# A target-attention kernel on eight cores: the softmax flow and the tail rebuilt, ten softmax groups in place of nine, the keys' transfers paced

**Profiler page.** How to read it: one execution, slowest core, us unless ns; L and a number is a source line. 1 busy time by engine, 2 the same in 40 slices (tenths; PEclk the granted TensorE clock), 3 DMA queues, 4 the chain that set the end, 5 groups by cost and what they waited for, 6 DMA issues and landing times.

```text
span 201.5 us, 3743 instructions; the slowest of 8 cores (198.1 to 201.5 us)
## 1 busy us (share of the span) xinstructions
PE 189.5 (94%) x1078; PEld 169.5 (84%) x1078; DVE 182.6 (91%) x529; ACT 177.6 (88%) x462; POOL 13.6 (7%) x17
## 2 busy tenths in 40 slices
PE   7599999999999999999999999999999999998583
PEld 6599998989898989898998989887989798976341
DVE  0569999998779998999999998999999999999996
ACT  2159997989999999989998999979999999997672
POOL 1000000000000000000000000000021003002930
PEclk9999999999999999999999999999999999999998
DMA  5679999995380007400460019100830470008300
GB/s 136 171 237 323 318 349 335 336 349 212 31 261 39 5 3 163 167 3 2 72 262 0 2 14 272 49 0 3 180 153 0 60 271 1 2 3 211 129 0 4
DMA packets 7892, 25.80 MB, mean 128 GB/s; under 512 B 1480, under 2 KB 2240, under 8 KB 7872
## 3 DMA queue, kind: packets, MB, share of 16 engines
q1 hardware_dynamic: 7728, 25.36, 41.4%
q10 hardware_dynamic: 144, 0.20, 0.6%
HBM read 25.40 MB, written 0.16 MB: 127 GB/s over the span
## 4 chain that ended last, share of the span: by engine, by line
DVE 50%; PE 19%; DMA 17%; issue 10%; ACT 2%; SPq 1%; DVEq 0%; ACTq 0%
DVE user_weights L525 14%; DVE hidden_low L542 13%; DMA spread<-probs_dram 11%; PE layer_ps L708 11%; DVE spread L627 10%; PE layer_ps L726 6%; DVE kept_exps L589 3%; DMA first_sb<-first 3%; DMA probs_dram<-probs 2%; DVE probs L613 2%; DVE layer_ps L627 2%; DVE masked_scores L574 2%; SPq L346 1%; PE layer_ps L694 1%; ACT exps L460 1%
## 5 line engine op out<-in xcount | busy, mean ns | idle before, releaser
L708 PE MATMUL layer_ps<-keys,user_weights 128*128 128x200 f32 x512 | 100.1, 340 | 0.1
L428 ACT ACTIVATE hidden<-layer_ps,biases 128x200 f32<-128x200 f32 x256 | 93.5, 509 | 5.8 <-PE layer_ps L708 5.6
L708 PEld LDWEIGHTS layer_ps<-keys,user_weights 128*128 128x128 f32 x512 | 89.1, 193 | 9.7 <-issue 9.0
L542 DVE TENSOR_TENSOR hidden_low<-hidden,hidden_high 128x800 fp32r<-128x800 f32 x64 | 63.3, 988 | 2.5 <-ACT hidden_high L437 2.5
L437 ACT CAST hidden_high<-hidden 128x800 fp32r<-128x800 f32 x62 | 59.2, 956 | 0.4
L525 DVE SCALAR_TENSOR_TENSOR user_weights<-first_sb,key_weights 128x256 f32<-128x256 f32 x128 | 55.5, 477 | 0.4 <-PE layer_ps L708 0.3
L726 PE MATMUL layer_ps<-hidden_high,w_high 128*128 128x400 f32 x128 | 53.0, 414 | 1.0 <-DVE hidden_low L542 0.9
L726 PE MATMUL layer_ps<-hidden_low,w_high 128*128 128x400 f32 x128 | 44.1, 345 | 0.0
L726 PE MATMUL layer_ps<-hidden_high,w_low 128*128 128x400 f32 x128 | 44.1, 344 | 0.0
L443 ACT ACTIVATE hidden<-layer_ps,second_sb 128x400 f32<-128x400 f32 x56 | 38.8, 695 | 1.1 <-PE layer_ps L726 1.0
L627 DVE SCALAR_TENSOR_TENSOR spread<-keys,spread 128x200 f32<-128x200 f32 x88 | 30.0, 379 | 3.3 <-DMA spread<-probs_dram 3.3
(11 more groups left out here) (45 smaller groups left out, 78.0 us busy)
## 6 DMA issues: line engine op xcount, KB each, us to landing
keys<-keys_t SPq DMA_DIRECT2D x15, 800.0 KB, 19.5
spread<-probs_dram SPq DMA_DIRECT2D x28, 400.0 KB, 6.2
keys<-keys_t SPq DMA_DIRECT2D x3, 200.0 KB, 7.4
first_sb<-first SPq DMA_DIRECT2D x1, 576.0 KB, 6.5
mask_int<-mask SPq DMA_DIRECT2D x28, 3.1 KB
probs_dram<-probs SPq DMA_DIRECT2D x28, 3.1 KB
keys<-keys_t ACTq DMA_DIRECT2D x1, 200.0 KB, 6.7
second_sb<-second SPq DMA_DIRECT2D x1, 129.5 KB, 6.5
```

The source lines that it names most:

```text
L428: last = nc.scalar.activation(hidden1[:, b, h, users(s)], layer1_ps[:, ps, h, users(s)], ACT.Relu, bias=biases[:, h, user:user + 1])
L542: nc.vector.tensor_tensor(hidden1_low[:, b], hidden1[:, pair % HIDDEN1_BUFS], hidden1_high[:, b].bitcast(F32), ALU.subtract).then_inc(low1 ...
L708: last = nc.tensor.matmul(layer1_ps[:, ps, h, users(s)], user_weights[:, b, s, h * P:(h + 1) * P], keys[:, pair, users(s)], start=True, st ...
```

**Starting point.**

| | before |
|---|---|
| time, median of 3 runs (lowest to highest) | 203.98 us (202.84 to 205.7) |
| the profiled execution's own time | 203.27 us |
| its span on the slowest core | 201.5 us |
| TensorE, VectorE, ScalarE, GpSimd busy | 94%, 91%, 88%, 7% |
| mean granted TensorE clock of that core | 0.998 |
| chain that ended last, by engine | VectorE 50%, TensorE 19%, DMA 17% |

**Reference program.**

```python
qe = broadcast(query[:, None, :], keys.shape)         # 1024 users, 200 keys, 128 features, fp32
att_in = concatenate([qe, keys, qe - keys, qe * keys], axis=-1)
h = relu(att_in @ W1 + b1)                            # 512 -> 256
h = relu(h @ W2 + b2)                                 # 256 -> 128
scores = where(mask > 0, (h @ W3 + b3)[..., 0], -10000.0)
probs = softmax(scores, axis=-1) * (mask > 0)
denom = probs.sum(axis=-1, keepdims=True)
probs = where(denom > 0, probs / maximum(denom, 1e-12), 0)
user_interest = einsum('bn,bnd->bd', probs, keys)
```

**Patch.**

- The ten groups are (4, 4, 8, 8, 8, 8, 8, 8, 4, 4) pairs; scores have two PSUM banks, and masked scores are overwritten there.
- The fill and the scaled probabilities are gone. The kept exponentials are spread unscaled, with their two inverses in the same row, and each group's sums are multiplied by the inverses at the end (`normalise`). `first_rows` is smaller, and `key_weights` moves from PSUM to SBUF.
- The exponentials of a group are issued one step later. The second layer's output is taken out by VectorE for the first 16 pairs, not 8.
- Of the keys, 11 chunks are issued ahead; after that two chunks follow each spread.
- The last two pairs skip the split and run layer 2 in whole fp32. ScalarE sums seven pairs at the end, on products that GpSimd makes four ahead of and three behind the last inverses. TensorE spreads the ninth group ahead of the last scores, and the last group's inverses behind its exponentials.

```diff
-GROUPS = (8, 8, 8, 8, 8, 8, 8, 4, 4)
+GROUPS = (4, 4, 8, 8, 8, 8, 8, 8, 4, 4)
...
-LAG_TOP = 8
+LAG_SCORE_HURRIED = 6
+LAG_MASKED = 5
+LAG_HIDE = 8
+LAG_EXPS = 9
 LAG_SUMS = 9
-LAG_PROBS = 10
 LAG_POOL = 13
-LAG_SCORE_HURRIED = 6
-HURRIED_LAG = {LAG_TOP: 7, LAG_SUMS: 8, LAG_PROBS: 8, LAG_POOL: 12}
+HURRIED_LAG = {LAG_HIDE: 7, LAG_EXPS: 8, LAG_SUMS: 8, LAG_POOL: 12}
 HURRIED_GROUPS = 2
-LAG_LATE_EXPS = 9
...
+POOLED_BY_ACT = 7
+SUMMED_BETWEEN = 2
+MADE_BEFORE = 4
+EARLY_HIDDEN2_BY_DVE = 16
...
 WARM_HEAD = 8
-WARM_SCORE = 3
-WARM_SPREAD = 4
+WARM_SPREAD = 9
...
-MASK_BUFS = 2
-KEEP_BUFS = 2
+SCORE_BUFS = 2
+MASK_BUFS = 3
+MASKED_BUFS = 2
 SPREAD_BUFS = 2
...
+CHUNKS_BEFORE_SPREADS = 11
+CHUNKS_PER_SPREAD = 2
...
-    EARLY_BY_ACT = range(GROUP_START[FIRST_HURRIED] - 2, GROUP_START[FIRST_HURRIED])
-    LATE_BY_ACT = range(FIRST_PAIR_BY_PE - GROUPS[FIRST_BY_PE - 1] - 2, FIRST_PAIR_BY_PE)
-    BY_ACT = (*EARLY_BY_ACT, *LATE_BY_ACT)
+    BY_ACT = range(FIRST_PAIR_BY_PE - POOLED_BY_ACT, FIRST_PAIR_BY_PE)
...
     SCORE_STEP = {p: p + (LAG_SCORE if GROUP_OF[p] < FIRST_HURRIED else LAG_SCORE_HURRIED)
-                  for p in range(QUADRANTS - 1, N_PAIRS, QUADRANTS)}
...
-    LATE_KEEP_STEP = {FIRST_BY_PE: N_PAIRS + 1, FIRST_BY_PE + 1: N_PAIRS + 3}
-    LATE_PROBS_STEP = {FIRST_BY_PE: N_PAIRS + 5, FIRST_BY_PE + 1: N_PAIRS + 6}
-    HIGH_STEP = {p: p + LAG_SPLIT1 for p in (0, N_PAIRS - 2)}
+                  for p in range(QUADRANTS - 1, N_PAIRS - 1, QUADRANTS)}
+    BEFORE_SCORES = range(FIRST_PAIR_BY_PE, FIRST_PAIR_BY_PE + 2)
+    AFTER_TOP = range(FIRST_PAIR_BY_PE + 2, GROUP_START[-1])
+    LATE_MASKED_STEP = {FIRST_BY_PE: N_PAIRS - 1, FIRST_BY_PE + 1: N_PAIRS}
+    LATE_HIDE_STEP = {FIRST_BY_PE: N_PAIRS + 2}
+    LATE_SUMS_STEP = {FIRST_BY_PE: N_PAIRS + 3}
+    HIGH_STEP = {p: p + LAG_SPLIT1 for p in (0,)}
     SPLIT_AT_ONCE = N_PAIRS - 4
-    HIDDEN2_BY_ACT = tuple(range(HIDDEN2_BUFS, N_PAIRS))
-    STEPS = max(*POOL_STEP.values(), *LATE_PROBS_STEP.values(), GROUP_LAST[-1] + LAG_LATE_EXPS) + 1
-    EARLY_PAIRS = LATE_BY_ACT[0]
+    WHOLE = (N_PAIRS - 2, N_PAIRS - 1)
+    SPLIT = [p for p in range(N_PAIRS) if p not in WHOLE]
+    HIDDEN2_BY_ACT = tuple(p for p in range(EARLY_HIDDEN2_BY_DVE, N_PAIRS)
+                           if p not in ALSO_BY_DVE)
+    STEPS = max(*POOL_STEP.values(), N_PAIRS + LAG_LAYER2) + 1
+    EARLY_PAIRS = GROUP_START[FIRST_BY_PE - 1]
...
-        first_rows = sb("first_rows", [P, QUADRANTS, P])
+        first_rows = sb("first_rows", [P, P])
...
         keys = sb("keys", [P, N_PAIRS, W])
+        key_weights = sb("key_weights", [P, H1])
...
         spread_done = sem("spread_done")
+        inverse_spread = sem("inverse_spread")
+        normalised = sem("normalised")
...
             g = GROUP_OF[pair]
             at = pair - GROUP_START[g]
-            return spread[:, g % SPREAD_BUFS, at * W:(at + 1) * W]
+            return spread[:, g % SPREAD_BUFS, at * ROW:at * ROW + W]
+        def inverses_of(g):
+            if g == N_GROUPS - 1:
+                return layer1_ps[:, :, :, 0:2].rearrange("p a h n -> p (a h) n")
+            if g == FIRST_BY_PE:
+                return layer1_ps[:, :, :, W:ROW].rearrange("p a h n -> p (a h) n")
+            rows = spread[:, g % SPREAD_BUFS, 0:GROUPS[g] * ROW]
+            return rows.rearrange("p (a n) -> p a n", n=ROW)[:, :, W:ROW]
...
+                sp.wait_ge(kept_written, 16 * QUADRANTS * (g + 1))
+                wait(sp, normalised, g - SPREAD_BUFS + 1)
...
                     load_mask(c - FIRST_CHUNKS + 1)
             for g in range(N_GROUPS):
+                if g < FIRST_BY_PE:
+                    spread_by_dma(g)
+                first_chunk = CHUNKS_BEFORE_SPREADS + g * CHUNKS_PER_SPREAD
+                for c in range(first_chunk, min(first_chunk + CHUNKS_PER_SPREAD, len(CHUNKS))):
+                    load_keys(c)
                 if g + MASK_BUFS < N_GROUPS:
                     load_mask(g + MASK_BUFS)
-                if g < FIRST_BY_PE:
-                    spread_by_dma(g)
...
                                         ).then_inc(products_done, 1)
-            for t in range(STEPS):
-                for pair in due(PRODUCT_STEP, t):
-                    products(pair)
+            pool.wait_ge(inverse_done, FIRST_BY_PE + 1)
+            wait_pooled(pool, BY_ACT[0] - 1)
+            for pair in BY_ACT[:MADE_BEFORE]:
+                products(pair)
+            pool.wait_ge(inverse_done, N_GROUPS)
+            for pair in BY_ACT[MADE_BEFORE:]:
+                products(pair)
...
                                          ).then_inc(exps_done, 1)
             for t in range(STEPS):
+                for g in groups_at(t, LAG_EXPS):
+                    exponentials(g)
                 for pair in pairs_at(t, LAG_SPLIT1):
-                    if pair < SPLIT_AT_ONCE and pair not in HIGH_STEP:
+                    if pair < SPLIT_AT_ONCE and pair not in HIGH_STEP and pair in SPLIT:
                         high1(pair)
                 for pair in pairs_at(t, LAG_HIDDEN1):
                     hidden_layer1(pair)
                 for pair in pairs_at(t, LAG_HIDDEN1):
-                    if pair >= SPLIT_AT_ONCE and pair not in HIGH_STEP:
+                    if pair >= SPLIT_AT_ONCE and pair not in HIGH_STEP and pair in SPLIT:
...
                 for pair in pairs_at(t, LAG_HIDDEN2):
                     if pair in HIDDEN2_BY_ACT:
                         hidden_layer2(pair)
-            for pair in SUMMED_AFTER:
+                for g in due(LATE_HIDE_STEP, t):
+                    exponentials(g)
+            for pair in BY_ACT[:SUMMED_BETWEEN]:
+                sum_products(pair)
+            exponentials(N_GROUPS - 1)
+            for pair in BY_ACT[SUMMED_BETWEEN:]:
                 sum_products(pair)
...
@@ -551,44 +565,38 @@
                 nc.vector.tensor_scalar(hidden2[:, b], layer2_ps[:, pair % LAYER2_BUFS, 0:W], b2_sb[:, 0:1], 0.0,
                                         ALU.add, ALU.max).then_inc(hidden2_by_dve, 1)
-            def make_keep(g):
+            def find_masked(g):
                 dve.wait_ge(mask_loaded[g % MASK_BUFS], 16 * QUADRANTS * (g // MASK_BUFS + 1))
-                wait(dve, kept_done, g - KEEP_BUFS + 1)
-                nc.vector.tensor_scalar(keep[:, g % KEEP_BUFS], mask_int[:, g % MASK_BUFS], 0.0, None, ALU.is_gt
-                                        ).then_inc(keep_done, 1)
-            def make_fill(g):
-                dve.wait_ge(keep_done, g + 1)
-                wait(dve, exps_done, 2 * (g - 1))
+                wait(dve, masked_hidden, g - MASKED_BUFS + 1)
+                nc.vector.tensor_scalar(masked[:, g % MASKED_BUFS], mask_int[:, g % MASK_BUFS], 0.0, None, ALU.is_le
+                                        ).then_inc(masked_done, 1)
+            def hide_masked(g):
+                dve.wait_ge(scores_done, (GROUP_LAST[g] + 1) // QUADRANTS)
+                dve.wait_ge(masked_done, g + 1)
                 if g == 0:
                     dve.wait_ge(masked_score_ready, 1)
-                nc.vector.tensor_scalar(masked_scores[:, g % 2].rearrange("p s n -> p (s n)"), keep[:, g % KEEP_BUFS],
-                                        0.0, masked_score[:, 0:1], ALU.mult, ALU.add).then_inc(fill_done, 1)
-            def read_scores(g):
-                dve.wait_ge(scores_done, (GROUP_LAST[g] + 1) // QUADRANTS)
-                dve.wait_ge(fill_done, g + 1)
-                nc.vector.copy_predicated(masked_scores[:, g % 2].rearrange("p s n -> p (s n)"),
-                                          keep[:, g % KEEP_BUFS].bitcast(I32), score_ps[:, 0:W]
-                                          ).then_inc(scores_read, 1)
+                nc.vector.copy_predicated(score_ps[:, g % SCORE_BUFS, 0:W], masked[:, g % MASKED_BUFS].bitcast(I32),
+                                          masked_score[:, 0:1].to_broadcast([P, W])).then_inc(masked_hidden, 1)
             def find_top(g):
-                dve.wait_ge(scores_read, g + 1)
-                nc.vector.tensor_reduce(minus_top[:, g % 2], masked_scores[:, g % 2], AX_X, ALU.max, negate=True
+                dve.wait_ge(masked_hidden, g + 1)
+                scores = score_ps[:, g % SCORE_BUFS, 0:W].rearrange("p (s n) -> p s n", s=2)
+                nc.vector.tensor_reduce(minus_top[:, g % 2], scores, AX_X, ALU.max, negate=True
                                         ).then_inc(minus_top_done, 1)
             def sums(g):
-                wait(dve, probs_done, g)
+                if g >= 2:
+                    dve.wait_ge(kept_written, 16 * QUADRANTS * (g - 1))
                 for s in range(2):
                     dve.wait_ge(exps_done, 2 * g + s + 1)
                     last = nc.vector.scalar_tensor_tensor(
-                        out=kept_exps[:, s], in0=exps[:, g % 2, s], scalar=1.0, in1=keep[:, g % KEEP_BUFS, users(s)],
-                        op0=ALU.mult, op1=ALU.mult, accum_out=kept_sum[:, s:s + 1])
```

(157 more changed lines are left out.)

67 lines of the change are left out of this document (19 added, 48 removed).

**Predicted.** TensorE was taken to set the loop's pace, VectorE close behind, so only the tail could gain: 2.2 us up to the last hiding plus 1 to 1.5 behind it, 3.4 in all, giving 200.6 us, range 198.2 to 203.6.

**Outcome.** The kernel now needs 2.6% less time.

The kernel takes 198.69 us (median of 4 runs, 197.96 to 199.16) against 203.41 us for the kernel before, measured beside it (median of 4, 202.61 to 205.7): the ratio is 0.9738, with a 95% interval of 0.9688 to 0.9788. The profiled execution took 198.51 us; its span on the slowest core is 196.6 us (201.5 before).

A forecast was written before the change was run, and what follows sets the result against it.

The forecast's parts named there:

- The loop is worth nothing: Loop from about 10 us: TensorE sets the pace, so relieving VectorE and pacing key transfers gain nothing; VectorE absorbs one added softmax round.
- The last hiding of masked scores 2.2 us earlier: Tail: VectorE's last overwriting of masked scores moves from 190.67 to about 188.5 us, as no scaling stands ahead of it.
- One to 1.5 us more behind it: Tail after the last hiding: shorter sums, no scaling and earlier pooling, half given back, leave a gain of 1 to 1.5 us.
- The wait for GpSimd's last three products: Tail end: three products, about 1.07 us each, then ScalarE's sums; with three small normalisations it gives back half the gain there.
- The unsplit pairs gain the casts' latency: Tail, last two pairs without a split: they gain only the casts' latency, counted inside the 1 to 1.5 us.
- The feared loss of 0.9 us in each group: Loop: VectorE loses 0.9 us in each of nine groups to later exponentials, adding 8 us, about 208.6; slower had chance 0.07.
- the likeliest case, within 2%: Whole kernel: a time within 2% of the kernel before, chance 0.55, against 0.38 for faster by over 2%.
- both terms: Tail: the last hiding of masked scores 2.2 us earlier, and 1 to 1.5 us more behind it; 3.4 in all.

**Why the prediction was right about the place and wrong about the size.**

**The main cause.** The tail, from the end of the last layer-1 matmul to the issue of the last store, fell from 21.28 to 15.37 us (means of eight cores), and the loop ahead of it stayed at 168.9 us. The main cause is that GpSimd's products hardly run any more beside VectorE's softmax work: with the products cut to 2 columns and nothing else changed, the tail of the kernel before fell by 4.1 us, the greatest single price that a run shows. The changed kernel escapes most of it: in its tail one sum of that work is still slowed, 0.56 us for 0.35. Several parts bring that about together. With the waits that order its products taken out, its tail grew by 1.5 us; with the last two pairs split again (into a high and a low part, ahead of layer 2) by 1.3; with the scaling of the kept exponentials by their inverses put back by 1.2 us or more. Those three make 4.0 of 5.9, as far as they can be added, which no run shows. The other 1.9 us was not measured by itself; fewer products by GpSimd in the tail (seven, where the kernel before had eight) and two more pairs pooled ahead of the last sums lie in it. Moving the products alone does not do it: in the kernel before, nine products held back until the last softmax group but one was scaled left the ratio at 1.0002. The last scaling then ended 0.65 us sooner, and from there to the last store it took 1.1 us more, with TensorE's last spreads at a lower granted clock after an idle wait.

**The loop is worth nothing: right in its sum.** The prediction had TensorE set the pace there and VectorE absorb the new group. The loop took 168.9 us before and after, and with groups, pacing and second-layer outputs set back the kernel stayed as fast (0.9717 against 0.9738, each against the kernel before beside it, well inside the intervals). But VectorE only just absorbs it: TensorE lost 0.45 us from 40 to 80 us, and with the scaling put back the loop grew by 2.2 us. That the scaling's removal was worth nothing in the loop holds with the groups of the kernel before (170.7 us without it, 171.0 with it, in runs made side by side), not with the new groups and outputs.

**The last hiding of masked scores 2.2 us earlier: the step that failed.** This is the VectorE copy with which the last group's softmax begins; the prediction had it wait for the scaling of the group before, 1.86 us beside GpSimd's products, and put it 2.2 us earlier without that scaling, behind TensorE's spread of four pairs. Counted from the last layer-1 matmul it came 3.2 us earlier on the profiled cores (11.43 to 8.19) and 4.5 as a mean of eight (12.66 to 8.19). Three things were mis-sized. First, the prediction charged GpSimd's nearness to the scaling alone, which lost 1.30 us by it; the sums and the denominator of the same group lost 1.84, as they took 0.70, 1.19 and 0.87 us where they take 0.37, 0.37 and 0.18 without GpSimd. Second, the two pairs without a split had no size there: split again, they put the hiding 1.4 us later (9.56). Third, the step was read on one core: the slowest core of the kernel before had the latest start (first layer-1 matmul at 9.39 us, the earliest of the eight at 7.18) and the shortest tail, 20.38 us. There the eight late products began 6.0 us after the last layer-1 matmul, and the hiding came at 11.43; on a core where they began at 3.9 us it came at 13.15. TensorE's spread of four pairs, which the change puts ahead of the last scores, took 0.96 us, where the first four took 2.95 before: matmuls on 32 rows ran beside one another (for the last group, two start at 190.50 and 190.51 us and last 0.60 each).

**One to 1.5 us more behind it: right as a mean.** From the hiding to the last store it was 8.62 us before and 7.18 after, 1.4 less. On the slowest cores, where the prediction read it, it was 1.8 less (8.95 and 7.12). The wait for GpSimd's last three products was there as said: they ran from 190.91 to 193.64 us, ScalarE's sums followed to 194.5, and the last normalisation came at 194.60.

**The unsplit pairs gain the casts' latency: the right mechanism, without a size.** It is worth 1.3 us, and it comes by VectorE and ScalarE, whose casts and low parts stood ahead of the softmax; layer 2 of the changed kernel ends 5.9 us after the last layer-1 matmul either way.

**The feared loss of 0.9 us in each group did not come.** The exponentials are now issued in the step in which VectorE needs them for its sums. VectorE waited for them four times, 2.5 us in all of the run, and the loop did not grow.

So 3.4 us were forecast, and the median fell by 4.7 (203.41 to 198.69). The time lay inside the range, close to its low end; the likeliest case, within 2%, did not come. On the core that ends last both terms were short, 3.2 us for 2.2 and 1.8 for 1 to 1.5; as a mean of the cores the first was half of what it should have been. That the time still fell inside the range is the range's width, and in part luck: the core that ends last had the shortest tail before, and so the least to gain.

**What to carry to other kernels.**

Price an engine's work by what the same instruction takes when the other engine is idle: here the sums, the denominator and the scaling beside GpSimd's products had twins, some 10 us earlier, at a fifth to a half of their length (0.36, 0.36, 0.16 and 0.56 us). When GpSimd helps VectorE in a tail, put its work beside VectorE operations that read from PSUM, and pause it for the short ones on the path. Read a tail on all cores from a common event, not on the core that happened to end last.

**What the runs showed of the hardware.**

In these traces, what slows VectorE beside GpSimd is where the operands are more than how long they are. A denominator of two elements took 0.16 us alone and 0.87 or 0.97 beside a product, about one product (0.91 us) in all; sums and pooling on SBUF went from 0.36 us to between 1.04 and 1.19; pooling with its weights in PSUM stayed at 0.36 to 0.41, and a reciprocal at 0.17. The Trainium skill, "SBUF — State Buffer", section "Who interferes with whom", says that a VectorE instruction with two inputs in SBUF contends with a GpSimd instruction that reads SBUF, that one with at most one such input outside certain fast modes does not, and that the later of the two waits until the other is through. By that rule the denominator and the sums wait and the PSUM pooling does not, and the traces agree with these numbers. The scaling, with one tensor in SBUF as its input, was slowed too, two pieces from 0.56 to 1.86 us; no run here shows in which mode it ran.

A moving start makes the cost move: where products start with the landing of a DMA, the tails of the eight cores lay 1.9 us apart in the kernel before and 1.1 in the changed kernel; with the products ordered by VectorE's inverses, seven of eight lay within 0.03 us.

TensorE's granted clock fell near the end of two runs. With GpSimd's products held back in the kernel before, TensorE was idle for 3.65 us ahead of its last four spreads on the profiled core; they ran at a mean granted clock of 0.65, between its levels of 1.2 and 2.4 GHz, and took 4.4 us, where at 1.00 in the kernel before they took 2.95. On three other cores the clock was 0.50, the lower level, and they took 5.7. With the scaling put back in the changed kernel, three cores had 0.50 to 0.55 in the last group's spread, and it took 1.6 to 1.7 us in place of 0.96.
